# Max pass, stacks and scores by even and odd heads in an attention and expert kernel

### What is the reference?

```python
def _L0_xattn_ref(q, k, v, W_proj, b_proj):
    ...
    scores = jnp.einsum('bhqd,bhkd->bhqk', qh, kh) * scale
    scores = jnp.where(dist[None, None] > WINDOW, -jnp.inf, scores)      # WINDOW = 64
    attn = jax.nn.softmax(scores, axis=-1)
    y = jnp.einsum('bhqk,bhkd->bhqd', attn, vh)
    ...
    return y @ W_proj.T + b_proj

def _L0_ffn_ref(x, Wg, W1, W2, W3):
    ...
    h = jax.nn.silu(h1) * h2
    expert_out = jnp.einsum('btei,edi->bted', h, W3)
    ...
    return jnp.einsum('bte,bted->btd', gating, expert_out)

x = x + jnp.tanh(g_xattn[0]) * _L0_xattn_ref(_layernorm(x), ctx_1024, ctx_1024, ...)
x = x + jnp.tanh(g_ffn[0]) * _L0_ffn_ref(_layernorm(x), ...)
```

### What was edited?

Score groups now take heads of one parity (the first two groups of a batch the even heads, the last two the odd ones), so the even half of a stack is free after the first 8 units. Stacks are sent by halves: the even half of batch b + 2 in unit 12 of batch b, the odd half in unit 0 of batch b + 1. The max pass of the next batch runs beside units 0 to 11 of batches 1 and 2 (it was 5 to 12), and beside 5 to 12 in batch 0 (6 to 12). The pass uses two PSUM banks in turn instead of four. The other two banks take the transposes, and in part the products, of projection and gate for batches 0 and 1. Preparation and weight scans are put in other units. The key split of batch 1 moves from GpSimd to VectorE, into the middle of the first max pass, together with the first norm's statistics; the query turn and split of batch 1 follow that pass, ahead of batch 0's scores. In the first pass each max unit has one more filler matmul.

```diff
-SCAN_UNIT = ((10, 11, 12, 13, 14, 15), (0, 0, 1, 1, 2, 2, 3, 3, 4), (0, 0, 1, 1, 2, 2, 3, 3, 4))
+SCAN_UNIT = ((8, 9, 10, 11, 12, 13, 14, 15), (2, 6, 11, 12, 13, 14, 14, 15), (2, 4, 6, 7, 9, 10, 12, 13))
-PREPARE = {2: ["ln1"], 12: ["xn"], 13: ["kpart1", "qturn", "xbias"], 14: ["ksplit", "qpart1"], 15: ["qsplit"]}
+PREPARE = ({7: ["kpart1", "ln1"], 8: ["ksplit", "xn"], 9: ["qturn", "xbias"], 10: ["qpart1"], 11: ["qsplit"], 12: ["even"]},
+           {4: ["kpart1", "ln1"], 5: ["ksplit", "xn"], 8: ["qturn"], 9: ["qpart1"], 10: ["qsplit"], 11: ["even"],
+            12: ["xbias"]})
+def heads_of(g):
+    first = DB * GROUP * (g % 2) + g // 2
+    return range(first, first + DB * GROUP - 1, DB)
...
+    steps = [("ln1", 0), ("xn", 0), ("qturn", 0), ("part1", 0, 0), ("split", 0, 0), ("part1", 0, 1), ("split", 0, 1),
+             ("stack", 0, 0), ("part1", 1, 0), ("vcopy", 0)]
+    smax = [("smax", 0, u) for u in range(NS * TPB)]
+    steps += smax[0:10] + [("ln1", 1), ("split", 1, 0)] + smax[10:]
+    steps += [("mrow", 0), ("mturn", 0), ("xn", 1), ("qturn", 1), ("part1", 1, 1), ("split", 1, 1), ("stack", 1, 0),
+              ("stack", 1, 1), ("bias",)]
...
-        first, last = (6, 13) if b == 0 else (5, 13)
+        first, last = (5, 13) if b == 0 else (0, 12)
...
-                steps += [("stack", b + 1, 0), ("stack", b + 1, 1), ("vcopy", b + 1)]
+                steps += [("stack", b + 1, 1), ("vcopy", b + 1)]
...
-            if b + 1 < B and v == last:
+            if b + 1 < B and v == 13:
                 steps.append(("mturn", b + 1))
...
+        turns = {}
+        for b in range(B - 2):
+            turns["pturn", b, 0] = turns["proj", b, 1] = turns["gturn", b, 1] = PT[0]
+            turns["pturn", b, 1] = turns["gturn", b, 0] = turns["gate", b, 1] = PT[1]
...
         def max_bank(i):
-            return (PS + PT)[i % 4], i - 3
+            return PS[i % 2], i - 1
...
-                elif step == ("split", 1, 0):
-                    pool.wait_ge(part1_ready[0], 2)
...
-                elif kind == "split" and step != ("split", 1, 0):
+                elif kind == "split":
...
+                    if step[2] % (NS * TPB // 2) == 0:
+                        for side in range(2):
+                            stacks_landed(pe, b, side, step[2] // (NS * TPB // 2))
+                    if b == 0:
+                        keep_warm(1)
...
-                        hh = GROUP * g + 2 * pair + h
+                        hh = heads_of(g)[2 * pair + h]
```

More of the change, by code:

```diff
@@ L157, in prepare @@
+def heads_of(g):
+    first = DB * GROUP * (g % 2) + g // 2
+    return range(first, first + DB * GROUP - 1, DB)
 def prepare(b, names):
-    made = {"kpart1": ("part1", b, 0), "ksplit": ("split", b, 0), "qpart1": ("part1", b, 1), "qsplit": ("split", b, 1)}
+    made = {"even": ("stack", b, 0), "kpart1": ("part1", b, 0), "ksplit": ("split", b, 0), "qpart1": ("part1", b, 1), "qsplit": ("split", b, 1)}
     return [made.get(name, (name, b)) for name in names]
 def schedule():
-    steps = [("ln1", 0), ("xn", 0), ("qturn", 0), ("part1", 0, 0), ("split", 0, 0), ("stack", 0, 0), ("part1", 0, 1),
-             ("split", 0, 1), ("stack", 0, 1), ("vcopy", 0), ("part1", 1, 0), ("split", 1, 0), ("stack", 1, 0)]
@@ L220, in schedule @@
             if b + 2 < B:
-                steps += prepare(b + 2, PREPARE.get(v, []))
+                steps += prepare(b + 2, PREPARE[b].get(v, []))
             if b == 0:
@@ L246, in post @@
 def post(b, v):
-    steps = [[], [("yturn", b, NG - 1), ("ynorm", b, NG - 1)], [("pturn", b, 0)], [("proj", b, 0), ("pturn", b, 1)],
-             [("proj", b, 1)], [("ln2", b)], [("xn2", b)], [("gturn", b, 0)], [("gate", b, 0)], [("gturn", b, 1)],
-             [("gate", b, 1)], [("top2", b, 0)], [("rank", b, 0), ("gates", b, 0), ("send", b, 0)]]
+    steps = [[], [("yturn", b, NG - 1), ("ynorm", b, NG - 1)], [("pturn", b, 0), ("pturn", b, 1)],
+             [("proj", b, 0), ("proj", b, 1)], [("ln2", b)], [("xn2", b)], [("gturn", b, 0), ("gturn", b, 1)],
+             [("gate", b, 0), ("gate", b, 1)], [("top2", b, 0)], [("rank", b, 0), ("gates", b, 0), ("send", b, 0)]]
+    if b == B - 2:
+        steps = [[], [("yturn", b, NG - 1), ("ynorm", b, NG - 1)], [("pturn", b, 0)], [("proj", b, 0), ("pturn", b, 1)],
+                 [("proj", b, 1)], [("ln2", b)], [("xn2", b)], [("gturn", b, 0)], [("gate", b, 0)], [("gturn", b, 1)],
+                 [("gate", b, 1)], [("top2", b, 0)], [("rank", b, 0), ("gates", b, 0), ("send", b, 0)]]
     return steps[v] if v < len(steps) else []
@@ L255, in build @@
     steps = schedule()
-    pm_use = {}
+    pm_use, freed = {}, {}
+    counts = {"pm_free": 0, "ts_ready": 0}
     for step in steps:
@@ L260, in build @@
             pm_use[step] = len(pm_use) + 1
+            by = "ts_ready" if step[0] in ("pturn", "gturn") and step[1] < B - 2 else "pm_free"
+            counts[by] += 1
+            freed[step] = counts[by]
     with ExitStack() as stack:
@@ L321, in build @@
         TILF, ONE8 = sb("TILF", [P, E]), sb("ONE8", [P, E])
-        PAST, BEF = sb("PAST", [1, NTILES, E]), sb("BEF", [1, NTILES, E])
+        late = XN[0:1, :, :, :, :].rearrange("p t b c h -> p (t b c h)")
+        PAST, BEF = (late[:, NTILES * E * i:NTILES * E * (i + 1)].rearrange("p (j e) -> p j e", e=E) for i in range(2))
         TE, TB, TR = sb("TE", [1, NTILES]), sb("TB", [1, NTILES]), sb("TR", [1, NTILES])
@@ L363, in build @@
             "p (t b q) -> p t b q", t=2, b=DB)]
+        turns = {}
+        for b in range(B - 2):
+            turns["pturn", b, 0] = turns["proj", b, 1] = turns["gturn", b, 1] = PT[0]
+            turns["pturn", b, 1] = turns["gturn", b, 0] = turns["gate", b, 1] = PT[1]
         def bank_of(step):
-            return tail.get(step, PM)
+            return tail.get(step, turns.get(step, PM))
         def ts_of(step):
-            return tail_ts[step[2]] if step in tail else TS
+            if step[1] >= B - 2:
+                return tail_ts[step[2]]
+            return TS if step[2] == 0 else C[:, step[1] % 2, 0:2, :].rearrange("p t (b q) -> p t b q", b=DB)
         P1, P2 = [PT[0], PS[0]], [PT[1], PS[1]]
@@ L388, in build @@
         parts_ready = [sem("k_parts_ready"), sem("q_parts_ready")]
-        stack_in, half_in = [sem("k_stack_in"), sem("q_stack_in")], sem("q_half_in")
+        stack_in = [[sem("k_even_in"), sem("k_odd_in")], [sem("q_even_in"), sem("q_odd_in")]]
+        first_in, ts_ready = sem("k_first_in"), sem("ts_ready")
         s_ready, max_taken = sem("s_ready"), sem("max_taken")
@@ L437, in queries_of, with stack_part @@
             return lo, hi, lo - (P * kt - WINDOW)
-        def stack_part(queue, b, side, part, slots, half=None):
+        def stack_part(queue, b, side, part, slots, half):
             if part == 0:
@@ L444, in stack_part, with stacks_landed @@
                 queue.wait_ge(parts_ready[side], 2 * b + part)
-            into, taken = (KS, QS)[side][:, b % 2, :, :], PART[:, side, part, :, :]
-            done = stack_in[side] if half != 0 else half_in
             for slot in slots:
[L448 to L452, removed]
+                queue.dma_start((KS, QS)[side][slot:PARTS:PARTS // HD, b % 2, half:H:DB, :],
+                                PART[:, side, part, half, :]).then_inc(stack_in[side][half], 16)
+        def stacks_landed(engine, b, side, half):
+            if side == 0:
+                engine.wait_ge(first_in, 96)
+            if side == 1 or b > 0:
+                engine.wait_ge(stack_in[side][half], 96 * (b + side))
         def pad_rows(queue, experts):
@@ L487, in _ @@
                     for side in range(2):
-                        sp.wait_ge(stack_in[side], 96 * B)
+                        for half in range(2):
+                            stacks_landed(sp, B - 1, side, half)
                     sp.dma_start(PAD[:, :, :], pad[0:E].rearrange("e p r -> p e r")).then_inc(pad_in, 16)
@@ L496, in _ @@
                         sp.wait_ge(v_ready, B)
+                        sp.wait_ge(ts_ready, freed["gturn", B - 3, 1])
+                        sp.wait_ge(pm_free, freed["gate", B - 3, 1])
                     stage, _, before = stage_of(i)
@@ L505, in _ @@
                     b = step[1]
-                    if b > 0:
+                    if b > 1:
                         sp.wait_ge(parts_ready[0], 2 * b + 1)
                         load_turned(b + 1)
-                elif step == ("stack", 0, 1):
+                elif step == ("stack", 0, 0):
+                    for part, slots in enumerate(SLOTS_OF[0]):
+                        if part == 0:
+                            sp.wait_ge(part1_ready[0], 1)
+                        else:
+                            sp.wait_ge(parts_ready[0], part)
+                        for slot in slots:
+                            sp.dma_start(KS[slot:PARTS:PARTS // HD, 0, :, :].rearrange("p h t -> p (h t)"),
```

(96 more changed lines are left out.)

12 lines of the change are left out of this document (4 added, 8 removed).

### What does the profiler show before the change?

The page is one execution under the profiler, slowest core; times in us unless marked ns, Lnnn a source line. Parts: engine busy times, 40 slices in busy tenths (PEclk is TensorE's granted clock), DMA queues, the critical chain, the costliest instruction groups (busy, mean ns, idle before and its releaser), DMA issues.

```text
span 477.0 us, 9793 instructions
## 1 busy us (share of the span) xinstructions
PE 381.0 (80%) x3273; PEld 206.5 (43%) x3277; DVE 301.5 (63%) x694; ACT 187.9 (39%) x322; POOL 134.5 (28%) x106
## 2 busy tenths in 40 slices
PE   1594869786897759887978882299999999999981
PEld 1141425443564435553644442045555555555540
DVE  5487236999677797873687798735444445554450
ACT  1010423362253523443677754024444444444440
POOL 2050500020110720206020534401453434444343
PEclk9855677988899779997978995579999999999996
DMA  5959097389920495102012791638898778877754
GB/s 181 221 178 288 14 321 287 96 266 236 385 86 1 126 257 197 48 1 83 11 45 89 220 414 61 158 66 138 141 144 134 137 138 140 138 132 133 132 99 44
DMA packets 98074, 71.41 MB, mean 150 GB/s; under 512 B 71583, under 2 KB 84703, under 8 KB 98015
## 3 DMA queue, kind: packets, MB, share of 16 engines
q1 hardware_dynamic: 83046, 57.90, 45.3%
q0 software_dynamic: 7728, 11.44, 13.2%
q10 hardware_dynamic: 7260, 1.55, 2.2%
HBM read 30.26 MB, written 13.42 MB: 92 GB/s over the span
## 4 chain that ended last, share of the span: by engine, by line
PE 57%; DVE 29%; DMA 6%; issue 4%; ACT 1%; POOL 1%; POOLq 0%; ACTq 0%; DVEq 0%
PE PT L1287 11%; PE PS L1287 10%; PE PK L1197 4%; PE PY L1298 3%; PE PY L1218 3%; DVE MXW L943 3%; PE PM L1298 3%; PE PK L1202 3%; DVE MX L877 3%; PE PS L1162 3%; PE PM L1260 3%; PE PT L1162 2%; DVE PART L871 2%; DVE KS L980 2%; PE PY L1300 2%
## 5 line engine op out<-in xcount | busy, mean ns | idle before, releaser
L706 ACT ACTIVATE PR<-PK 128x384 f32<-128x384 f32 (+1 forms) x128 | 65.3, 544 | 82.0 <-PE PK L1202 81.2
L655 POOL DMA_INDIRECT out<-PR,XG x39 | 60.8, 1559 | 106.6 <-DMA out<-PR,XG 62.9
L1197 PE MATMUL PK<-CB 128*128 128x384 bf16 (+1 forms) x128 | 51.2, 400 | 9.2 <-DMA QS<-MT 7.4
L641 POOL DMA_INDIRECT xs<-XR,POS x32 | 35.2, 1100 | 59.6 <-DVE XR L1043 47.3
L1202 PE MATMUL PK<-QS,KS 99*128 99x192 bf16 (+1 forms) x256 | 50.7, 283 | 0.0
L759 ACT ACTIVATE VA<-VA 128x512 f16<-128x512 f32 x39 | 24.6, 630 | 57.9 <-DVE VA L1068 57.9
L1071 DVE TENSOR_TENSOR VA<-VA 128x512 f16<-128x512 f32 x39 | 27.0, 693 | 27.2 <-ACT VA L759 26.5
L1218 PE MATMUL PY<-PR,VA 128*32 128x192 f32 (+1 forms) x512 | 41.7, 395 | 0.7 <-ACT PR L706 0.7
L877 DVE TENSOR_REDUCE MX<-PS 128x3 f32<-128x480 f32 (+1 forms) x48 | 28.1, 599 | 18.7 <-PE PS L1162 18.4
L1202 PEld LDWEIGHTS PK<-QS,KS 99*128 99x128 bf16 x256 | 27.4, 107 | 16.6 <-issue 5.7
L877 DVE TENSOR_REDUCE MX<-PT 128x3 f32<-128x480 f32 (+1 forms) x48 | 28.1, 598 | 9.6 <-PE PT L1162 8.9
(11 more groups left out here) (205 smaller groups left out, 716.4 us busy)
## 6 DMA issues: line engine op xcount, KB each, us to landing
W1S<-w SPq DMA_DIRECT2D x27, 512.0 KB, 8.2
KS<-PART SPq DMA_DIRECT2D x24, 256.0 KB, 5.4
QS<-PART SPq DMA_DIRECT2D x18, 256.0 KB, 6.6
C<-w SPq DMA_DIRECT2D x8, 512.0 KB, 5.6
VA<-w SPq DMA_DIRECT2D x5, 512.0 KB, 9.5
X<-x SPq DMA_DIRECT2D x4, 512.0 KB, 7.4
W1S<-ctx_t SPq DMA_DIRECT2D x4, 512.0 KB, 5.2
C<-ctx_in SPq DMA_DIRECT2D x4, 512.0 KB, 8.0
```

What stands on the lines that cost most here:

```text
L641: pool.indirect_dma_start(xs[:, :], bass.IndirectOffsetOnAxis(POS[:, t, k:k + 1], 0), XR[:, t, k, :], None).then_inc(sent, 16)
L655: pool.indirect_dma_start(out[:, :], bass.IndirectOffsetOnAxis(XG[:, j, 0:1].bitcast(U32), 0), YO[:, j % 4, :], None, compute_op=ALU.add). ...
L706: nc.scalar.activation(PR[:, n % P_BUFS, 2 * pair:2 * pair + 2, 0:w], PK[pair][:, 0:2 * w].rearrange("p (h q) -> p h q", h=2), ACT.Exp).th ...
L1197: nc.tensor.matmul(bank_, ident_b, CB[:, C_MT + c0:C_MT + c0 + w].unsqueeze(1).to_broadcast([P, 2, w]), start=True, stop=False, skip_group ...
```

### How long did it take before?

| what | us |
|---|---|
| time before, median of 3 (lowest to highest) | 475.73 (475.61 to 475.92) |
| the profiled execution's own time | 478.92 |
| its span in the trace | 477.0 |
| TensorE (PE) busy, share of the span | 381.0, 80% |
| VectorE (DVE) busy | 301.5, 63% |
| ScalarE (ACT) busy | 187.9, 39% |
| GpSimd (POOL) busy | 134.5, 28% |
| mean of one max reduction (two bank pairs, 48 each) | 0.599 and 0.598 |
| mean of one weight scan (24 of them) | 1.210 |

### Did it help?

Run time went up by 2.9%.

The kernel became slower: 487.99 us median (487.48 to 489.92, 4 runs) against 475.67 us (475.03 to 475.92, 4 runs), a ratio of 1.029 (95% interval 1.025 to 1.033). The profiled execution after took 488.19 us with a span of 486.2 us.

A forecast was written before the change was run, and what follows sets the result against it. From 95 to 218 us TensorE and VectorE were taken to limit in turn, each partly waiting on the other. 475.7 - 11 (idle time back) + 4 (longer first pass) - 2 (query work moved) gave about 467 us, range 457 to 477.

The forecast's parts named there:

- 4 us on the longer pass: First max pass: two banks replacing four, the key split, batch 1's statistics and 24 filler matmuls were to cost 4 us.
- 2 us off for work that moves beside the transfer of the maxima: Start: turning and splitting batch 1's queries moves into the 6.87 us transfer of the maxima, worth about 2 us.
- The prediction's worst case, 14 us: First max pass: 24 filler matmuls at 0.592 us each would add 14 us at worst.
- The higher clock that the fillers may bring: First max pass: the fillers may raise the clock, making their cost less than 14 us.
- The 11 us from spreading them: Attention batches, 95 to 218 us: max units starting with the batch help return half of VectorE's idle time, about 11 us.
- The round trips that the prediction wanted broken: Attention batches: turns get banks of their own, which breaks some round trips; part of the 11 us gain.
- The slower case: Low-clock fillers lengthen the first pass by 10 us, TensorE waits behind scans, only 5 us return: about 481 us; slower 0.24.

### Why was the prediction wrong?

The main cause of the loss is two things that the change brought, a first max pass made longer by filler matmuls and half stacks that reach the next batch late; together they are worth 11.9 us. With the 24 fillers left out of the first max pass and the even half stacks sent earlier, and all the rest of the change kept, the kernel took 476.38 us, the time of the kernel before (477.03 us on that chip), where the change as it is took 488.31 us. Alone, the earlier half stacks gave 479.32 us and the missing fillers 484.03 us.

- **The first pass was priced far too low.** The prediction put 4 us on the longer pass and took 2 us off for work that moves beside the transfer of the maxima. Batch 0's scores start 11.3 us later (61.1 against 49.8 us). The fillers hold TensorE's queue 0.40 us each at the low clock, about 9.6 us for 24, and the wait behind the key split in the middle of the pass is 4.1 us; the shorter transfer of the maxima (3.6 us instead of 6.9) gives part back. The prediction's worst case, 14 us, took the 0.592 us that a filler's record lasts, not the 0.40 us that it holds the queue; it then counted on a higher clock, and the 4 us were to cover the wait behind the split as well. (It also read the pass as beginning at 25.3 us; its first mask is at 22.99 us.) With the fillers out, the first scores started at 53.6 us. Of the 2 us expected back nothing shows in the length of batch 0, 54.0 us against 52.8.
- **The higher clock that the fillers may bring hardly came.** In the changed kernel the granted clock rose from 0.50 to 1.00 at 35.5 us and fell back at 38.9 us, while TensorE stood behind the key split; it was 0.50 for the rest of the pass. In a second profiled execution of it the clock was 0.50 from 30 us to the end of the pass, and the scores started at 61.1 us as well. With the split moved behind the pass and the fillers kept, the profiled execution had it at 1.00 from 36 to 46 us, a unit with its filler took 0.73 us instead of about 1.2, and the scores started at 51.8 us. With no fillers the scores started at 53.6 us with the split in the pass and at 50.6 us without. So in these single executions the fillers cost 7.5 us with the split in the pass and 1.2 us without it; that the split is what kept the clock down is not shown. The Trainium skill (TensorE: Matmul & The Clock Gate, "Wait — 56ns, not 53.3ns?") gives 426.7 ns from start to start for 512 columns at 1.2 GHz and 215.7 ns at 2.4 GHz; the trace agrees within 0.03 us, with 0.40 and 0.22 us.
- **That max units could start with the batch was taken for granted.** The 11 us from spreading them became a loss of 1.1 us over batches 0 to 2 (174.1 against 173.0 us). The prediction looked at which engine was busy, not at the queue that sends the stacks. In the trace the 12 half transfers stood in that queue behind a weight load that waited for a scan, and went out at about 0.64 us each, so that the query parts that were ready at 103.2 us had landed only at 118.0 us. With the keys sent some units earlier and the queries ahead of the next weight loads the three batches took 167.7 us and the kernel 479.32 us, 8.7 us under the change. The waits for the stacks that this took away were 2.6 and 3.3 us long. The Trainium skill (Perfetto Trace Analysis, What "DMA-bound" means) names the sequencer of the issuing engine, full of DMA slices, as a limit of its own beside the DMA engines. The chain of waits agrees: from 172.9 to 181.9 us it runs through issues in SyncE's queue, and only one transfer, 2.41 us, stands behind them. But the DMA engines were busy for 0.83 of the time from 172.9 to 184.3 us, so they are not excluded as a second limit.
- **The expected gain was there, at half its size, because one wait took another's place.** With the fillers out and the half stacks earlier, batches 0 to 2 took 168.0 us, 5.0 us less than before, against the forecast of 11; the first scores were still 3.4 us later than before. The round trips that the prediction wanted broken did break: TensorE's waits for the one bank that turns, projection, gate and ranks shared fell from 25.7 us over the three batches to 7.6. But the max pass had two banks in turn instead of four, and TensorE then waited 17.0 us for max reductions, up to 4.1 us at a time in batch 1, where it had waited for none before. The 11 us had no term against them for that. Nor could all of VectorE's idle time be filled: in batch 1 it is idle for 17.7 of 64.4 us, before for 12.6 of 61.5 us, with a granted clock of 0.79 against 0.89. How much of the new waits comes from the two banks, how much from the other VectorE work that now stands between reductions, and how much the clock adds was not tried.
- **A shorter first pass is not worth its length.** With neither fillers nor split in the pass the scores started 10.5 us earlier and the kernel still took 487.42 us. The keys of batch 1 went out from 50.6 us instead of 38.9, and the max pass of batch 1 waited 3.6 us for its stacks; its first unit came at 63.7 us, no earlier than the 63.2 us of the kernel that only leaves the fillers out. Behind that wait the granted clock was 0.50 for some five microseconds, where the other kernel had 1.00; the rest of the loss was not traced. The end of the pass was only one of two things that batch 0 needs; the stacks of the next batch are the other.
- **The slower case** in the prediction (481 us: fillers at the low clock lengthen the pass by 10 us, two banks make TensorE wait, and only 5 us come back) had the long pass and the waits for reductions right, and 5.0 us is what came back once the half stacks were earlier. It lacked the half stacks that come late.

### What carries over to other kernels?

When work may start earlier, price what has to arrive first, and read the issuing queue in order: what stands ahead of the transfer there, and how long each issue takes. Filler matmuls cost their full length as long as the clock stays low (0.40 us each here, against 0.22 us at the full clock), so put them down at that price unless a trace shows the higher clock. When banks are taken from one exchange between two engines and given to another, count the waits on both sides: here 17.8 us of waits went and 15.2 us came, before the late half stacks.

### What was not expected of the hardware?

Halving a stack transfer from 256 to 128 KB hardly shortened its issue: 12 whole ones took 8.91 and 9.05 us of SyncE's queue at the two changes of batch, 12 halves 8.06 to 9.15 us, so that sending a stack in halves nearly doubles the queue's time. And with 3.1 us of VectorE's work moved out of a pass, TensorE's granted clock stayed at 1.00 for ten microseconds of it, where it had been 0.50, and the next stage started 9.3 us earlier, three times what was moved. That is one profiled execution; three others, with fillers and split both in the pass, show 1.00 for 3.4 us or not at all from 24 us to its end.
